# A four-layer cross-attention kernel: nominal order, norm roots and weight ring changed

## The diff under test

The constant that maps an attention lane's own time to the phase's time gets a point: its first 20 units are placed at -20 to 0, in the phase before, and the remaining 90 are stretched over 110. The estimates of some steps change, and `room` holds back the first `qk`, `g` and each `down` until the GpSimd part that they need has been placed in the plan. The root becomes one `pow` on GpSimd behind one VectorE step. L1's attention weights are no longer resident; they go through the ring, which has eight slots, in chunks of two heads' pairs (six transfers each), for every group anew. `LEADS` holds the same leads as before.

```diff
-SLOTS = 4
+SLOTS = 8
...
-    whole = ((0, 0), (110, 110))
+    whole = ((0, -20), (20, 0), (110, 110))
...
-        softmax = ... (("DVE", 0.65 if kind != "cross" else 0.85), ("ACT", 2.35))
+        softmax = ... (("DVE", 0.65 if kind != "cross" else 0.9), ("ACT", 3.05 if kind == "cross" else 2.35))
...
-        return chain(("PE", 0.42 if n in HALVED else 0.85), ("DVE", 1.8))
+        return chain(("PE", 0.42 if n in HALVED else 0.85), ("DVE", 0.25), ("POOL", 0.75 if n in HALVED else 1.1))
...
+def early_norm(step, n):
+    return (3 * n - 1, 1) if step == "g" else (3 * n - 3, 0)
...
-    return token[0] == "g" and not first_use(token) or token[0] == "l1h" and token[3] % 2 == 0
+    return token[0] == "g" and not first_use(token) or token[0] in ("l1k", "l1h") and token[3] % 2 == 0
...
+        if (step in ("g", "qk") and last == 0 and (("spread", s, turn, *early_norm(step, key)), "POOL") not in end
+                or step == "down" and (("u", *token[1:]), "POOL") not in end):
+            return None
...
-    w_q = sb("w_q", [P, DT, L1_INNER])
-    w_kv = sb("w_kv", [P, 2 * L1_INNER])
-    w_o = sb("w_o", [P, JT, D])
...
+                if key[0] == "l1":
+                    c = key[3]
+                    some = slice(2 * c * P, 2 * (c + 1) * P)
+                    q.dma_start(ring[:, 0:512]..., a["L1_Wkv"]...[:, :, some]).then_inc(here, 16)
+                    q.dma_start(ring[:, 512:1024]..., tiles(a["L1_Wq"])[:, :, some]).then_inc(here, 16)
+                    for t in range(2):
+                        for e in range(2):
...
+                            q.dma_start(ring[at:at + 64, 1024 + e * D:1024 + (e + 1) * D], rows).then_inc(here, 16)
+                    return
...
 # VectorE, step "sums"
-                    V.tensor_scalar(w, bank(token)[...], -0.5 * RSQRT_UNIT / D, -0.5 * RSQRT_UNIT * eps, ALU.mult, ALU.add)
-                    V.tensor_scalar(y.bitcast(I32), w.bitcast(I32), -0.5, RSQRT_SEED, ALU.mult, ALU.add)
-                    ... seven more steps, each waiting for the one before
+                    V.tensor_scalar(st.var[:, some], bank(token)[:, 0:some.stop - some.start], 1.0 / D, eps, ALU.mult, ALU.add
+                                    ).then_inc(var_ready[s].sem, 1)
 # GpSimd, step "sums"
+                    pool.wait_ge(*var_ready[s].at(turn, RUN[n, h] + 1))
+                    G_.tensor_tensor(st.rstd[:, some], st.var[:, some], minus_half.broadcast_to([P, some.stop - some.start]), ALU.pow).then_inc(rstd_ready[s].sem, 1)
```

More of the change, by code:

```diff
@@ L35 @@
 EPS_RMS, EPS_LN = 1e-6, 1e-5
-RSQRT_UNIT = 1.5 ** (1 / 7)
-RSQRT_SEED = float(0x5F3759DF - (1 << 30) - 3843802)
-SLOTS = 4
+SLOTS = 8
 UNITS = 4
@@ L212, with kind_of @@
 LOADED = 6.0
-BULK = ("g", "silu", "u", "down", "l1h", "w2")
+LEADS = dict.fromkeys(((step, None) for step in ("g", "silu", "u", "down", "l1h", "w2")), 0.0)
+def kind_of(token):
+    step = token[0]
+    if step in ("scores", "prob", "trans", "pv"):
+        return step, token[3][0]
+    return (step, token[3]) if step in ("squares", "sums", "spread", "mean") else (step, None)
 def parts(step, where):
@@ L226, in parts @@
             return chain(("PE", 1.8), ("DVE", 0.4), ("ACT", 1.2))
-        softmax = (("DVE", 1.3), ("ACT", 0.55)) if by_vector(where[0]) else (("DVE", 0.65 if kind != "cross" else 0.85), ("ACT", 2.35))
+        softmax = (("DVE", 1.3), ("ACT", 0.55)) if by_vector(where[0]) else (("DVE", 0.65 if kind != "cross" else 0.9), ("ACT", 3.05 if kind == "cross" else 2.35))
         return chain(("PE", 0.02 if where[0][2] % 2 else {"l1": 2.0, "self": 1.35, "cross": 1.05}[kind]), *softmax)
@@ L334, in follows @@
             "l1k": of(None, ("ctx",)) + (of("PE", ("scores", ("l1", 1, (last - 4) | 1))) if last is not None and last > 3 else []),
-            "l1v": of("PE", ("l0pv", 1)) + (of("PE", ("pv", ("l1", 1, last // 2 * 2 - 3))) if last is not None and last > 3 else []),
+            "l1v": of("PE", ("l0pv", 1), ("l1k", (last or 0) // 2 * 2)) + (of("PE", ("pv", ("l1", 1, last // 2 * 2 - 3))) if last is not None and last > 3 else []),
             "l1q": of(None, ("spread", 1, 0), ("l1k", last)), "wo": of(None, ("pv", ("l1", 1, (last or 0) | 1))), "res1": of(None, ("wo", JT - 1)),
@@ L392, in schedule @@
 def schedule(nominal):
-    place = {token: when - (0.0 if token[0] in BULK else LEAD) for when, token in nominal}
+    place = {token: when - LEADS.get(kind_of(token), LEAD) for when, token in nominal}
     heads = {}
@@ L454, in room @@
         step, s, turn, *where = token
-        key = where[0] if where else None
+        key, last = (where[0], where[-1]) if where else (None, None)
         if step == "weigh":
             return slot()
+        if (step in ("g", "qk") and last == 0 and (("spread", s, turn, *early_norm(step, key)), "POOL") not in end
+                or step == "down" and (("u", *token[1:]), "POOL") not in end):
+            return None
         if begins_chunk(token):
@@ L549, in schedule @@
             heads[step, s].pop()
-            if step == "l1h" and where[0] % 2 == 0:
+            if step == "l1k" and where[0] % 2 == 0:
+                chunks.append((("l1", s, turn, where[0] // 2), ("wo", s, turn, where[0] + 1)))
+            elif step == "l1h" and where[0] % 2 == 0:
                 chunks.append((("f1", s, turn, where[0] // 2), ("w2", s, turn, where[0] + 1)))
@@ L613, in transfers @@
     found = [(BEGIN[token, "SP"], token) for token in ORDER["SP"] if token[0] == "store" or token[2]]
-    for chunk, n in CHUNKS.items():
-        found.append((END[CHUNK_ENDS[n - SLOTS], "PE"] if n >= SLOTS else -1.0, ("chunk", *chunk)))
     for token in ORDER["POOL"]:
@@ L618, in transfers @@
             found.append((END[token, "POOL"], ("keep", *token[1:])))
+    for chunk, n in CHUNKS.items():
+        free = END[CHUNK_ENDS[n - SLOTS], "PE"] if n >= SLOTS else -1.0
+        if chunk[0] == "ffn" and not first_use(chunk):
+            free = max(free, END[("weigh", 0, 0, *chunk[3:]), "POOL"])
+        found.append((free, ("chunk", *chunk)))
     return [token for _, token in sorted(found, key=lambda v: v[0])]
@@ L705, in xattn_kernel @@
     turn_sign = small[:, 4:5]
+    minus_half = small[:, 5:6]
     ident = sb("ident", [P, P])
@@ L738, in xattn_kernel @@
         st.media_raw = raw[:, :].bitcast(U8).rearrange("p (a s) -> p a s", s=S)
-        norm = sb(f"norm_{x}", [P, 16])
-        st.minus_half_var, st.rstd, st.step_a, st.step_b = (norm[:, k * PAIRS:(k + 1) * PAIRS] for k in range(4))
+        norm = sb(f"norm_{x}", [P, 2 * PAIRS])
+        st.var, st.rstd = norm[:, 0:PAIRS], norm[:, PAIRS:2 * PAIRS]
         st.arena = sb(f"arena_{x}", [P, 7168])
@@ L777, in xattn_kernel @@
     s_ident, s_const, s_setup, s_table = sem("s_ident"), sem("s_const"), sem("s_setup"), sem("s_table")
-    s_types, s_early, s_blank = sem("s_types"), sem("s_early"), sem("s_blank")
+    s_types, s_early, s_blank, s_half = sem("s_types"), sem("s_early"), sem("s_blank"), sem("s_half")
     s_tanh, s_tiled = sem("s_tanh"), sem("s_tiled")
-    w_loaded = {k: sem(f"w_{k}_loaded") for k in (0, 1, 2, 3)}
+    w_loaded = {k: sem(f"w_{k}_loaded") for k in (0, 2, 3)}
     chunk_loaded = [sem(f"chunk{k}_loaded") for k in range(SLOTS)]
@@ L797, in xattn_kernel @@
     runs = len(NORM_RUNS)
-    var_ready, rsqrt_step, rstd_ready = pair("var_ready", runs), pair("rsqrt_step", 7 * runs), pair("rstd_ready", runs)
+    var_ready, rstd_ready = pair("var_ready", runs), pair("rstd_ready", runs)
     x0_ready, normed = pair("x0_ready", 2), pair("normed", 4)
@@ L890, in loads @@
     def loads(key):
+        if key[0] == "l1":
+            return 6
         return 2 if key[0] == "f1" else (8 if key[4] == FT - 1 else 6 if first_use(key) else 4)
@@ L910, in chunk, with l1_weights @@
         return w_ring[:, n % SLOTS, :], (chunk_loaded[n % SLOTS], count)
+    def l1_weights(s, turn, j):
+        ring, there = chunk("l1", s, turn, j // 2)
+        v = ring.rearrange("p (i e n) -> p i e n", i=6, e=2)
+        return {"k": v[:, 0, j % 2], "v": v[:, 1], "q": ring[:, 512:1024].rearrange("p (k e n) -> p k e n", k=DT, e=2)[:, :, j % 2],
+                "o": ring[:, 1024:1536].rearrange("p (e d) -> p e d", e=2)[:, j % 2]}, there
     def f1_weights(ring):
@@ L995, in load_chunk @@
                     step, s, turn, *where = CHUNK_ENDS[n - SLOTS]
-                    if step == "w2":
+                    if step == "wo":
+                        q.wait_ge(*wo_done[s].at(turn, where[0] + 1))
+                    elif step == "w2":
                         q.wait_ge(*w2_done[s].at(turn, where[0] + 1))
@@ L1002, in load_chunk @@
                 here = chunk_loaded[n % SLOTS]
+                if key[0] == "l1":
+                    c = key[3]
+                    some = slice(2 * c * P, 2 * (c + 1) * P)
+                    q.dma_start(ring[:, 0:512].rearrange("p (a n) -> p a n", a=2), a["L1_Wkv"].rearrange("p (a n) -> p a n", a=2)[:, :, some]).then_inc(here, 16)
```

(35 more changed lines are left out.)

## The computation

```
x = L0(x, ctx)        # attention to a memory, sigmoid gate, rmsnorm
x = L1(x, ctx, mask)  # layernorm, 16-head cross-attention, gelu MLP of 1024
for layer in (2, 3):  # two expert sets; a token takes "v" or "l" by its type
    n = rms_norm(x, ln_in_w)                       # norm 3n-3
    q, k, v = split(where(vm, n @ v_qkv, n @ l_qkv))
    q, k = rotary(q, k)
    x = x + where(vm, sdpa(q,k,v,causal) @ v_dense, sdpa(...) @ l_dense)
    n = rms_norm(x, ln_post_cross_w)               # norm 3n-2
    x = x + sdpa(n @ cq_w, ctx @ ck, ctx @ cv) @ cdense_w
    n = rms_norm(x, ln_post_attn_w)                # norm 3n-1
    x = x + where(vm, swiglu_v(n), swiglu_l(n))    # inner width 688
rms_norm(x, w) = w * x * rsqrt(mean(x*x) + eps)
```

## The kernel as it stood

| | |
|---|---|
| time, median of 3 (lowest to highest) | 2561.38 us (2556.99 to 2561.51) |
| the profiled execution's own time | 2557.74 us |
| its span in the trace | 2555.9 us |
| PE, DVE, ACT, POOL busy share of the span | 95%, 59%, 50%, 39% |
| chain that ended last: PE, DVE, ACT, issue, POOL | 75%, 9%, 9%, 4%, 2% |
| granted TensorE clock, mean | 0.995 |
| DMA: moved, mean rate | 115.48 MB, 45 GB/s |

### Its profile

The page is one execution under the profiler, slowest core; times in us unless marked ns, Lnnn a source line. Parts: engine busy times, 40 slices in busy tenths (PEclk is TensorE's granted clock), DMA queues, the critical chain, the costliest instruction groups (busy, mean ns, idle before and its releaser), DMA issues.

```text
span 2555.9 us, 53963 instructions
## 1 busy us (share of the span) xinstructions
PE 2437.9 (95%) x20295; PEld 1456.4 (57%) x20295; DVE 1507.5 (59%) x3448; ACT 1284.0 (50%) x4306; POOL 993.3 (39%) x996
## 2 busy tenths in 40 slices
PE   6999989999999999999999999999999999999998
PEld 3546545655565655565555564656655555566564
DVE  2536647777443755776644474777755456476763
ACT  2336527547342654665634364557554347275563
POOL 0025335656110534565411151655621034265552
PEclk9999999999999999999999999999999999999999
DMA  8000022122210002111210101112031010211112
GB/s 209 1 29 11 13 71 61 27 67 60 77 51 25 10 5 65 51 32 50 82 58 21 34 2 48 35 38 70 20 92 60 2 34 2 63 32 44 51 32 73
DMA packets 158330, 115.48 MB, mean 45 GB/s; under 512 B 31348, under 2 KB 155640, under 8 KB 157944
## 3 DMA queue, kind: packets, MB, share of 16 engines
q1 hardware_dynamic: 153616, 111.72, 15.0%
q10 hardware_dynamic: 4456, 0.29, 0.2%
HBM read 103.44 MB, written 8.52 MB: 44 GB/s over the span
## 4 chain that ended last, share of the span: by engine, by line
PE 75%; DVE 9%; ACT 9%; issue 4%; POOL 2%; ACTq 1%; DMA 0%; DVEq 0%; SPq 0%; POOLq 0%
PE bank L1458 10%; ACT Ebuf L1570 5%; PE bank L1085 5%; PE bank L1171 5%; PE bank L1363 5%; PE bank L1372 4%; PE bank L1475 4%; PE bank L1344 4%; PE bank L1351 4%; PE bank L1398 3%; PE bank L1464 2%; PE bank L1147 2%; PE bank L1324 2%; PE bank L1335 2%; PE bank L1308 2%
## 5 line engine op out<-in xcount | busy, mean ns | idle before, releaser
L1978 POOL TENSOR_TENSOR Ebuf<-Ebuf,row_rcp 128x512 f32<-128x512 f32 (+1 forms) x328 | 342.9, 1050 | 811.0 <-DVE row_rcp L1801 810.0
L1780 DVE TENSOR_REDUCE minus_max<-bank 128x8 f32<-128x512 f32 (+1 forms) x328 | 220.0, 674 | 99.5 <-PE bank L1147 75.3
L1570 ACT ACTIVATE Ebuf<-bank,minus_max 128x64 f32<-128x64 f32 x800 | 239.4, 333 | 17.7 <-DVE minus_max L1780 16.6
L1579 ACT ACTIVATE PT<-bank 128x512 f32<-128x512 f32 (+1 forms) x328 | 190.9, 610 | 105.5 <-PE bank L1171 104.4
L1171 PE MATMUL bank<-ident,Ebuf 128*128 128x128 f32 x1296 | 198.4, 281 | 14.5 <-POOL Ebuf L1978 11.4
L1171 PEld LDWEIGHTS bank<-ident,Ebuf 128*128 128x128 f32 x1296 | 145.5, 143 | 70.3 <-issue 50.2
L1570 ACT ACTIVATION_READ_ACCUMULATOR Ebuf<-bank,minus_max 128x1 f32 x800 | 180.9, 226 | 0.0
L1458 PE MATMUL bank<-xs_b,w_ring 128*128 128x512 f32 (+1 forms) x384 | 168.4, 601 | 2.8 <-DVE xs_b L1871 2.1
L1458 PE MATMUL bank<-xs_a,w_ring 128*128 128x512 f32 (+1 forms) x384 | 168.9, 602 | 1.8 <-POOL w_ring L2029 1.8
L1801 DVE RECIPROCAL row_rcp<-row_sum 128x8 f32<-128x8 f32 (+1 forms) x328 | 65.1, 200 | 108.7 <-ACT Ebuf L1570 103.1
L1785 DVE TENSOR_TENSOR Ebuf<-bank,minus_max 128x512 f32<-128x512 f32 x160 | 110.7, 692 | 16.6
(11 more groups left out here) (337 smaller groups left out, 5550.5 us busy)
## 6 DMA issues: line engine op xcount, KB each, us to landing
w_ring<-differences SPq DMA_DIRECT2D x70, 384.0 KB, 3.4
w_ring<-in_L_W SPq DMA_DIRECT2D x64, 256.0 KB, 2.9
w_ring<-in_L_l_gate SPq DMA_DIRECT2D x80, 128.0 KB, 3.3
w_ring<-in_L_l_up SPq DMA_DIRECT2D x80, 128.0 KB, 3.1
w_ring<-in_L_l_down SPq DMA_DIRECT2D x80, 128.0 KB, 3.1
differences<-w_ring SPq DMA_DIRECT2D x10, 384.0 KB, 2.9
w_ring<-differences SPq DMA_DIRECT2D x56, 48.0 KB, 1.9
arena_a<-in_x SPq DMA_DIRECT2D x4, 512.0 KB
```

Source lines behind the costliest of these rows:

```text
L1570: last = A(Ebuf[:, u % UNITS, cell], bank(token)[:, cell], ACT.Exp, bias=minus_max[:, u % UNITS, c:c + 1], scale=query_scale(st, key) if k ...
L1579: A(PT[:, t % PTS, 0:width(key) * S], bank(token)[:, 0:width(key) * S], ACT.Copy).then_inc(pt_ready, 1)
L1780: V.reduce_max(minus_max[:, u % UNITS, 0:g], cells(bank(token)[:, 0:g * S]), AX_X, negate=True).then_inc(maxed, 1)
L1978: G_.tensor_tensor(v, v, row_rcp[:, n % 3, 0:g].unsqueeze(2).broadcast_to([P, g, S]), ALU.mult).then_inc(probs_ready, 1)
```

## A guess before measuring

The prediction took TensorE to bound the kernel. It subtracted 48 us for the order from 2561 us, with nothing for root or ring, giving about 2513 us, range 2450 to 2580 us.

## Timing with the edit

New time over old: 0.9719, so faster.

The kernel after takes 2487.49 us (median of four runs, 2485.89 to 2488.67) against 2559.18 us for the kernel before on the same chip: a ratio of 0.9719, 95% interval 0.9706 to 0.9731, or about 72 us less. The profiled execution's span is 2484.1 us. The forecast was 2513 us, in a range of 2450 to 2580 us.

A forecast was written before the change was run, and what follows sets the result against it.

The forecast's parts named there:

- What bounds the kernel: Whole program: TensorE bounds it, busy 2437.9 of 2555.9 us; 118 us idle and 108 us of fillers are what can be won.
- The root wins under 10 us: Norms: moving the reciprocal root off VectorE wins under 10 us alone, as TensorE waited 9.7 us for stream a's norm tile.
- The root's steps take 1.4 us per norm: Norms on VectorE: nine steps of about 160 ns, 1.4 us per norm; eight leave, some 133 us over 104 norms.
- The order wins 48 us: Sixteen handovers between attention stages: each loses 9 us, about 144 us together; the new order wins a third, some 48 us.
- The ring counts zero: Weight transfers: the ring adds about 22 MB to 115 MB at a mean 45 GB/s, counted as zero time.
- The way to the other side: Norms: order wins nothing, roots queue on GpSimd, TensorE waits 1 us longer at a third; about 2595 us, slower chance 0.24.

## Afterwards

### Why the prediction was right in its range and wrong in its terms

The forecast of a faster kernel and its range held. Its sum gave 48 us of gain, all from the new nominal order of the steps; the reciprocal root's move to GpSimd was put at under 10 us and left out of the sum, the ring of eight weight slots at nothing. Measured were 72 us, and the shares are others. That the sum came as near as 25 us is luck: a term too large stood in for two that were missing. The main cause of the gain is the root's move from VectorE to GpSimd: put alone into the kernel before it took the time from 2558.5 to 2520.1 us, and taking it alone out of the kernel after, the order of every engine's work unchanged, raised the time from 2487.5 to 2547.4 us.

**What bounds the kernel: right.** TensorE's work hardly changed (2329.5 to 2325.9 us without fillers); 68 of the 72 us came out of its idle time and its fillers (the dummy products that it runs in foreseen waits), which the prediction had named as all there is to win.

**The root wins under 10 us: the step that failed.** The prediction argued that VectorE isn't the bound and that TensorE waited for the norm tile, which holds the roots, only 9.7 us in one stream. Both are true, and the conclusion isn't. The waits for the tile in both streams, 20.8 us, went almost whole when the root alone was moved in the kernel before, and are most of the 26 us of idle time that went; the prediction had read one stream's wait. The scheduler had also foreseen part of the norm's time and filled it: 8.9 us of fillers went with it. In the kernel after, with the root alone put back on VectorE, waits for two things that VectorE makes behind the root, the softmax's reciprocals and the sums of squares, rose by 24.6 us, and those for the tile by 17.6 us. Of these 33 waits for reciprocals and squares 19 have root steps on VectorE just ahead; for the others the link is not shown. Some 10 of the 59.9 us that this run lost are, by estimate, the clock's (mean granted share 0.993 against 0.997). A chain of small steps on an engine that runs in order delays what stands behind it, and a view of the waits for the chain's own tile shows only one of those delays.

**The root's steps take 1.4 us per norm: too little.** The prediction's 160 ns a step are the median. Here are, from the groups by line of the kernel before, the two most delayed of the nine steps of stream a with their busy time and mean ns, and the last two steps:

```profile
L1834 DVE TENSOR_TENSOR norm_a<-norm_a 128x2 f32<-128x2 f32 (+1 forms) x52 | 20.5, 394 | 1.8
L1831 DVE TENSOR_SCALAR norm_a<-norm_a 128x2 int32<-128x2 int32 (+1 forms) x52 | 19.3, 372 | 1.8
...
L1845 DVE SCALAR_TENSOR_TENSOR norm_a<-norm_a 128x2 f32<-128x2 f32 (+1 forms) x52 | 9.2, 177 | 1.8
L1848 DVE SCALAR_TENSOR_TENSOR norm_a<-norm_a 128x2 f32<-128x2 f32 (+1 forms) x52 | 9.2, 177 | 1.8
```

The eight steps that left sum to 196 us over both streams by this view, where the prediction had 133 us. Some of them stand still while GpSimd works. The timeline of VectorE at one of them in the kernel before, and GpSimd's at the same time:

```profile
1255.73 0.17 DVE L1831 TENSOR_SCALAR norm_b<-norm_b 128x2 int32<-128x2 int32 x1
1255.93 0.88 DVE L1834 TENSOR_TENSOR norm_b<-norm_b 128x2 f32<-128x2 f32 x1
1256.85 0.16 DVE L1836 TENSOR_TENSOR norm_b<-norm_b 128x2 f32<-128x2 f32 x1
```
```profile
1255.75 1.05 POOL L1978 TENSOR_TENSOR Ebuf<-Ebuf,row_rcp 128x512 f32<-128x512 f32 x1 [0.40 <-DVE row_rcp L1801]
```

The step of two elements a lane (L1834) takes 0.88 us instead of 0.16 and ends at 1256.81 us, when GpSimd's multiply ends (1256.80). The one-input step ahead of it (L1831) was held in other places, too, at most for 3.06 us. Of the 104 executions of each of these two steps 29 took over 0.25 us, and every one of them ended within 0.06 us of the end of a GpSimd instruction. The step that stays on VectorE reads the accumulator bank and never took more than 0.16 us. How much of the root's gain is these 63 us of holding, and how much the steps themselves, no run separates. The Trainium skill's "SBUF — State Buffer", section "SBUF: two separate sides", gives a rule for the two-input step: GpSimd and a VectorE instruction with two inputs in SBUF, the on-chip memory, share a port pair that whoever starts first holds for its whole instruction. The trace agrees: the two-input step ended with the multiply that it had met, 0.72 us late.

**The order wins 48 us: right about where, only partly about how, and too large.** The new order is worth 18.6 to 21.3 us, by putting the old order back under the new and the old ring. The prediction said that the entering attention stage gains by precedence over the other stream's cross-attention tail. With the entrance placed at 0, without that precedence, every engine's list comes out the same; what acts is that the attention steps stand earlier, by up to 20 of a phase's 110 units, against the other stream's feed-forward work. So the two norms of a handover, the place where the streams change roles, no longer meet: in the one halfway through the kernel the last attention product moved from 1.3 us behind the last feed-forward product's start to 3.4 us ahead of it. That handover's loss of idle time and fillers fell from 9.0 us to 4.7 us, but only 1.9 us of that is the order's (6.6 us with the old order alone put back); the root alone in the kernel before took 1.8 us off it (7.2 us). The estimate, a third of sixteen losses of 9 us, is 3 us per handover; 18.6 to 21.3 us over sixteen are some 1.2 to 1.3 us.

**The ring counts zero: wrong.** It is worth 16.0 to 18.8 us, though it moves 22 MB more. About 7 us lie in the start. The queue of ScalarE's own instructions up to its first work in the kernel before, with 3 MB of resident weights issued ahead, and in the kernel after (us from the start, us, what):

```profile
10.74 4.48 ACTq L1514 DMA_DIRECT2D gains<-in_L_ln_ff_b  x1
...
25.22 1.08 ACT L1541 ACTIVATE xT_a<-bank 128x512 f32<-128x512 f32 x2
```
```profile
10.25 0.64 ACTq L1545 DMA_DIRECT2D gains<-in_L_ln_ff_b  x1
...
18.57 1.08 ACT L1572 ACTIVATE xT_a<-bank 128x512 f32<-128x512 f32 x2
```

ScalarE issues the small loads itself, and with the resident weights issued ahead its issues last to 23.9 us instead of 17.2 us; its first copy comes 6.6 us earlier in the kernel after. Why an issue takes longer there is not shown. With the old ring under the new order TensorE's first products waited 9.8 us for that copy instead of 2.1 us. The rest shows in the fillers: with a ring of four that kernel runs 108.1 us of them, with eight 97.2 us. Which of its transfers or slots makes that difference wasn't tried.

**The way to the other side: did not happen.** The prediction's strongest way to a slower kernel was roots queueing on GpSimd behind its multiplies, at 1 us of TensorE's time for a third of the norms. A power takes 0.70 us at the median, and TensorE waited for it 2.0 us in all in the kernel after.

The terms in one line, from the kernel before on: root 38.5 us, order about 20, ring about 17, the other estimates and the holding back none that shows (between a loss of 5 us and nothing), together 71 us of the 72 us. They don't simply add: the root is worth 38.5 us in the old order and 52 to 60 us in the new one (52 with the lists made anew for the slower root, 60 with them unchanged and a lower clock). Why it is worth more there is only partly shown; the waits say what rose, not which lists caused it.

### What to carry to other kernels

Cost a chain of small steps by its mean and by everything that stands behind it in its engine's list, not by the median of a step and the wait for its result. When a VectorE step of a few elements that reads on-chip memory has a mean far above its median, look at what GpSimd runs at that moment. When a scheduler fills foreseen waits with dummy work, count the fillers with the idle time, as a wait may stand in either.

### What the runs showed of the hardware

A power on GpSimd takes 0.70 us at the median over 128x2 values and 1.01 to 1.09 us on average over 128x4. The nine VectorE steps took 1.7 us over 128x4 values with GpSimd idle and 2.9 us over 128x2 beside GpSimd's multiplies (from 1168.94 to 1170.68 us and from 1173.29 to 1176.20 us in the kernel before). So for a few values per lane one instruction beat nine on the engine that is slower per element: a 128x512 multiply takes GpSimd 1.05 us, a VectorE operation on two tensors of that size 0.69 us. One issue of a small load on ScalarE's queue took 4.48 us in the kernel before, behind 3 MB of resident loads, 2.48 us in the kernel after with these loads and the old ring put back, and 0.64 us in the kernel after.
